# Long convolution and wavelet layer: where the residual of the last addition comes from

**Profiler page.** How to read it: one execution, slowest core, us unless ns; L and a number is a source line. 1 busy time by engine, 2 the same in 40 slices (tenths; PEclk the granted TensorE clock), 3 DMA queues, 4 the chain that set the end, 5 groups by cost and what they waited for, 6 DMA issues and landing times.

```text
span 2208.7 us, 43821 instructions
## 1 busy us (share of the span) xinstructions
PE 2020.5 (91%) x16912; PEld 1847.9 (84%) x16912; DVE 1370.6 (62%) x1842; ACT 1207.9 (55%) x1796; POOL 1167.3 (53%) x772
## 2 busy tenths in 40 slices
PE   5999997999999998999999998899999999677655
PEld 4889997899899997899899998899999998566544
DVE  2225556766746666776756667766656666788744
ACT  1335555666555555666645555666645555556433
POOL 0004445666545555666635555666635555677633
PEclk9999999999999999999999999999999999999889
DMA  5775552444565553344475554244465554011122
GB/s 162 189 201 166 157 156 53 119 126 127 157 185 167 164 164 91 92 133 125 137 200 160 164 164 125 75 125 131 128 194 167 165 164 116 20 44 44 52 77 86
DMA packets 214939, 291.12 MB, mean 132 GB/s; under 512 B 16721, under 2 KB 148305, under 8 KB 214737
## 3 DMA queue, kind: packets, MB, share of 16 engines
q1 hardware_dynamic: 214736, 288.33, 45.8%
HBM read 220.89 MB, written 67.37 MB: 131 GB/s over the span
## 4 chain that ended last, share of the span: by engine, by line
PE 77%; DVE 9%; POOL 5%; issue 4%; DMA 3%; ACT 2%; DVEq 0%; SPq 0%; POOLq 0%; ACTq 0%
PE ps L268 11%; PE ps L307 11%; PE ps L325 10%; PE ps L259 9%; PE ps L279 9%; PE ps L334 6%; PE ps L258 5%; PE ps L270 5%; PE ps L294 5%; PE ps L295 4%; PE ps L316 4%; DVE mixed L468 3%; POOL both L535 3%; DMA img<-in_x 3%; DVE cols L482 2%
## 5 line engine op out<-in xcount | busy, mean ns | idle before, releaser
L541 POOL TENSOR_TENSOR turned<-coef,turned 128x512 fp32r<-128x512 f32 x256 | 366.2, 1430 | 630.4 <-ACT turned L392 630.4
L528 POOL TENSOR_TENSOR mixed<-mixed,t_sb 128x1024 f32<-128x1024 f32 x256 | 487.8, 1906 | 256.5 <-ACT mixed L383 256.5
L451 DVE SCALAR_TENSOR_TENSOR conv<-img,bias_sb,ps 128x256 f32<-128x256 f32 x512 | 223.2, 478 | 522.1 <-PE ps L270 522.1
L371 ACT COPY coef<-ps 128x512 f32<-128x512 f32 x256 | 155.6, 608 | 558.1 <-PE ps L279 558.1
L535 POOL TENSOR_TENSOR both<-mixed 128x512 f32<-128x512 f32 x256 | 326.3, 1275 | 145.1 <-DVE mixed L468 145.1
L462 DVE TENSOR_TENSOR mixed<-ps,v_sb 128x1024 f32<-128x1024 f32 x256 | 312.2, 1220 | 64.8 <-POOL both L535 49.4
L259 PE MATMUL ps<-toep_x,img 128*128 128x128 f32 x2048 | 337.1, 277 | 16.2 <-DMA img<-in_x 8.4
L468 DVE SCALAR_TENSOR_TENSOR mixed<-mixed,signs 128x1024 f32<-128x1024 f32 x256 | 347.2, 1356 | 0.0
L307 PEld LDWEIGHTS ps<-mix,spec 64*128 64x128 f32 x4096 | 253.6, 190 | 109.6 <-issue 91.7
L307 PE MATMUL ps<-mix,spec 64*128 64x128 f32 x4096 | 303.0, 288 | 29.3 <-DVE mixed L462 18.5
L268 PE MATMUL ps<-toep_y,rows 128*128 128x256 f32 x1024 | 327.5, 402 | 0.2 <-DVE conv L451 0.2
(11 more groups left out here) (37 smaller groups left out, 2711.4 us busy)
## 6 DMA issues: line engine op xcount, KB each, us to landing
toep_y<-taps_dram SPq DMA_DIRECT2D x256, 256.0 KB, 4.1
img<-in_x SPq DMA_DIRECT2D x128, 512.0 KB, 4.9
out<-done SPq DMA_DIRECT2D x256, 256.0 KB, 4.2
img<-in_x SPq DMA_DIRECT2D x128, 256.0 KB, 3.8
toep_x<-taps_dram SPq DMA_DIRECT2D x128, 256.0 KB, 3.5
toep_x<-taps_dram SPq DMA_DIRECT2D x128, 128.0 KB, 3.1
v_sb<-in_v_tab SPq DMA_DIRECT2D x1, 512.0 KB, 5.3
t_sb<-in_tau_tab SPq DMA_DIRECT2D x1, 512.0 KB, 6.1
```

The lines of the kernel that those rows point to most:

```text
L528: G.tensor_tensor(v, v, t_sb[:, h * ITEMS + q, :].unsqueeze(2).to_broadcast([P, 16, CH]), ALU.subtract).then_inc(diff_ready, 1)
L541: G.tensor_tensor(turned[:, v % 2, 1, :, :, :].rearrange("p c b (g r) -> p c (b g) r", r=2), coef[:, h, :, :, 2 * cp:2 * cp + 2, :].rearra ...
```

**Timings so far.**

- median of 3 runs: 2212.51 us (2210.28 to 2214.13)
- the profiled execution: 2210.48 us, span 2208.7 us
- mean granted TensorE clock: 0.985
- TensorE matmul busy (PE): 2020.5 us, 91%
- VectorE (DVE): 1370.6 us, 62%
- ScalarE (ACT): 1207.9 us, 55%
- GpSimd (POOL): 1167.3 us, 53%
- DMA: 291.12 MB, mean 132 GB/s; the main queue's packets take 45.8% of 16 engines' span

**Computes.**

```python
# layer 0; hx, hy come from a small network with sines, one row per channel
k = einsum('ijk,imk->ijmk', hx, hy)[0].transpose(2, 0, 1)     # x: (4, 64, 256, 256)
y = irfft2(rfft2(x, s=(512, 512)) * rfft2(k, s=(512, 512)) / 512, s=(512, 512))[..., :256, :256]
x = y + x * bias[:, None, None]
# layer 1
f1 = haar2d(x)
acc = zeros_like(f1)
for i in range(2):
    f4 = einsum('bchw,oc->bohw', f1 * v[i], conv_w[i])
    acc = acc + sign(f4) * relu(abs(f4) - tau[i])
out = haar2d(acc, inverse=True) + x
```

**Change tried.** The residual no longer goes through the transform. Each convolution result is written to a tensor in memory as soon as it is there, and read back into one of three buffers a step before the inverse unit's last matmul is taken; the final copy from PSUM becomes an addition. The four transposes of each item and the addition that gathered them are gone; GpSimd's sum of the branches is written straight into `coef`, and the scale writes its result in another order of columns for that. The last matmul of the inverse gets the bank of its own that the transposes had, and each batch takes 70 steps in place of 71.

```diff
-STEPS = 64 + 71 * BATCH + 8
+STEPS = 64 + 70 * BATCH + 8
...
-            inv_at[end + 10 + j] = b * 2 * UNITS + j
+            inv_at[end + 9 + j] = b * 2 * UNITS + j
...
-        spec = sb("spec", [P, 4, 2, SIDE])
+        spec = sb("spec", [P, 2, 2, SIDE])
+        resid = sb("resid", [P, 3, 2, SIDE])
...
-        both = sb("both", [P, 512])
...
+        conv_dram = nc.dram_tensor("conv_dram", [N_UNITS, P, 2, SIDE], f32, kind="Internal")
...
+            def keep_conv(u):
+                sp.wait_ge(conv_ready, u + 1)
+                sp.dma_start(conv_dram[u], conv[:, u % 2, :, :]).then_inc(kept[u % 2], 16)
+
+            def load_resid(v):
+                after(sp, done_ready, v - 2)
+                sp.wait_ge(kept[v % 2], 16 * (v // 2 + 1))
+                sp.dma_start(resid[:, v % 3, :, :], conv_dram[v]).then_inc(resid_loaded[v % 3], 16)
...
+                    keep_conv(fwd_at[step])
                 if step - 1 in inv_at:
                     store(inv_at[step - 1])
+                if step + 1 in inv_at:
+                    load_resid(inv_at[step + 1])
...
-            def haar_cols(k, inverted):
+            def haar_cols(k):
...
-                after(pe, done_ready, inverted)
...
-            def turn_spec(k):
-                after(pe, thresholded, k)
-                v = ps[:, B_TURN, :].rearrange("p (r b m) -> p r b m", r=2, b=NBLK)
-                for g in range(2):
-                    for qb in range(NBLK):
-                        last = nc.tensor.transpose(v[:, g, qb, :], spec[:, k % 4, g, qb * P:(qb + 1) * P], eye[:, :])
-                last.then_inc(turn_psum, 1)
...
-            def inv_rows(v, spectra):
+            def inv_rows(v):
                 pe.wait_ge(cols_ready, v + 1)
-                after(pe, spec_ready, spectra)
                 after(pe, done_ready, v)
                 for part in range(2):
-                    last = mm(ps[:, B_SPEC, :], inv_blk[:, :], cols[:, part, :, :].rearrange("p c w -> p (c w)"),
+                    last = mm(ps[:, B_DONE, :], inv_blk[:, :], cols[:, part, :, :].rearrange("p c w -> p (c w)"),
                               start=part == 0, stop=part == 1)
...
-                if step - 2 in item_at:
-                    turn_spec(item_at[step - 2])
...
-                after(act, turn_psum, k - 3)
+                after(act, mix_psum, k - 1)
...
             def take_conv(u):
...
+                if u >= 2:
+                    dve.wait_ge(kept[u % 2], 16 * (u // 2))
...
             def scale(k):
                 dve.wait_ge(mix_psum, k + 1)
-                after(dve, both_ready, k - 2)
-                V.tensor_tensor(mixed[:, k % 3, :].rearrange("p (r c) -> p r c", c=CH),
-                                ps[:, B_MIX:B_MIX + 2, :].rearrange("p g (r c) -> p (g r) c", c=CH),
-                                table(v_sb, k), ALU.mult).then_inc(scaled, 1)
+                after(dve, thresholded, k - 2)
+                _, h, q = item_place(k)
+                V.tensor_tensor(mixed[:, k % 3, :].rearrange("p (m g c) -> p g m c", g=2, c=CH),
+                                ps[:, B_MIX:B_MIX + 2, :].rearrange("p g (m c) -> p g m c", c=CH),
+                                v_sb[:, h * ITEMS + q, :].rearrange("p (g m) -> p g m", g=2).unsqueeze(3).to_broadcast([P, 2, 8, CH]),
+                                ALU.mult).then_inc(scaled, 1)
...
-            def gather(k):
-                _, h, q = item_place(k)
-                dve.wait_ge(both_ready, k + 1)
-                dve.wait_ge(turn_psum, k + 1)
-                view = "p (r b m) -> p r b m"
-                V.tensor_tensor(coef[:, h, :, 2 * q:2 * q + 2, :, :].rearrange("p b g c r -> p r b (g c)"),
-                                ps[:, B_TURN, :].rearrange(view, r=2, b=NBLK), both[:, :].rearrange(view, r=2, b=NBLK),
-                                ALU.add).then_inc(thresholded, 1)
...
-                V.tensor_copy(done[:, v % 2, :, :].rearrange("p c w -> p (c w)"), ps[:, B_SPEC, :]).then_inc(done_ready, 1)
+                dve.wait_ge(resid_loaded[v % 3], 16 * (v // 3 + 1))
+                V.tensor_tensor(done[:, v % 2, :, :].rearrange("p c w -> p (c w)"), ps[:, B_DONE, :],
+                                resid[:, v % 3, :, :].rearrange("p c w -> p (c w)"), ALU.add).then_inc(done_ready, 1)
...
             def add_branches(k):
                 pool.wait_ge(soft_ready, k + 1)
-                after(pool, thresholded, k)
-                v = mixed[:, k % 3, :].rearrange("p (g i m c) -> p i g m c", g=2, i=PAR, m=4)
-                G.tensor_tensor(both[:, :].rearrange("p (m g c) -> p g m c", m=4, g=2), v[:, 0], v[:, 1],
-                                ALU.add).then_inc(both_ready, 1)
+                _, h, q = item_place(k)
+                v = mixed[:, k % 3, :].rearrange("p (i r b n) -> p i r b n", i=PAR, r=2, b=NBLK)
+                G.tensor_tensor(coef[:, h, :, 2 * q:2 * q + 2, :, :].rearrange("p b g c r -> p r b (g c)"), v[:, 0], v[:, 1],
+                                ALU.add).then_inc(thresholded, 1)
```

More of the change, by code:

```diff
@@ L37, in last_forward_step @@
 def last_forward_step(b):
-    return 64 + 71 * b
+    return 64 + 70 * b
 def schedule():
@@ L57, in conv_wavelet_kernel @@
 def conv_wavelet_kernel(nc, x, net_tab, bias,
-                        mix_t, v_tab, tau_tab, norm_tab, rows_tab, fwd_tab, inv_tab, blk_tab, eye_tab, out):
+                        mix_t, v_tab, tau_tab, norm_tab, rows_tab, fwd_tab, inv_tab, blk_tab, out):
     f32 = mybir.dt.float32
@@ L78, in conv_wavelet_kernel @@
         inv_blk = sb("inv_blk", [P, P], f32r)
-        eye = sb("eye", [P, P])
         mix = sb("mix", [P, PAR * CH])
@@ L107, in conv_wavelet_kernel @@
         taps = spec[:, 0, :, :].rearrange("p a b -> p (a b)")
-        inv_in = both[:, :].rearrange("p (b w) -> p b w", b=NBLK)
+        inv_in = resid[:, 0, :, :]
         blk_in = done[:, 0, 0, 0:P]
@@ L112, in conv_wavelet_kernel @@
         taps_dram = nc.dram_tensor("taps_dram", [2 * CH, PAD], f32, kind="Internal")
-        B_SPEC, B_ROWS, B_CONV, B_COEF, B_MIX, B_COLS, B_TURN = 0, 1, 2, 3, 4, 6, 7
+        conv_dram = nc.dram_tensor("conv_dram", [N_UNITS, P, 2, SIDE], f32, kind="Internal")
+        B_SPEC, B_ROWS, B_CONV, B_COEF, B_MIX, B_COLS, B_DONE = 0, 1, 2, 3, 4, 6, 7
         net_loaded = sem("net_loaded")
@@ L128, in conv_wavelet_kernel @@
         y_loaded = [sem(f"y_loaded{s}") for s in range(2)]
+        kept = [sem(f"kept{s}") for s in range(2)]
+        resid_loaded = [sem(f"resid_loaded{s}") for s in range(3)]
         stored = [sem(f"stored{s}") for s in range(2)]
@@ L140, in conv_wavelet_kernel @@
         mix_psum = sem("mix_psum")
-        turn_psum = sem("turn_psum")
         scaled = sem("scaled")
@@ L145, in conv_wavelet_kernel @@
         soft_ready = sem("soft_ready")
-        both_ready = sem("both_ready")
         thresholded = sem("thresholded")
@@ L156, in conv_wavelet_kernel @@
         done_ready = sem("done_ready")
-        N_CONST = 11
+        N_CONST = 10
         def after(eng, s, n):
@@ L163, in after @@
                 eng.wait_ge(s, n)
-        def upto(at, step):
-            return max((at[t] + 1 for t in range(step, step - 80, -1) if t in at), default=0)
         block = ctx.enter_context(nc.Block())
@@ L173, in _ @@
             half = lambda t, a, n: t[a * 64:a * 64 + n]
-            loads = [(rows_fwd[:, :], rows_tab), (fwd[:, :, :], fwd_tab), (inv_in, inv_tab), (blk_in, blk_tab), (eye[:, :], eye_tab),
+            loads = [(rows_fwd[:, :], rows_tab), (fwd[:, :, :], fwd_tab), (inv_in, inv_tab), (blk_in, blk_tab),
                      (half(mix, 0, CH), mix_t), (half(mix, 1, CH), mix_t),
@@ L306, in mix_channels @@
                             r = slice(gp * CH, (gp + 1) * CH)
-                            last = mm(v[:, gp, :, g, qb, :], spec[r, k % 4, g, qb * P:(qb + 1) * P], mix[r, :],
+                            last = mm(v[:, gp, :, g, qb, :], spec[r, k % 2, g, qb * P:(qb + 1) * P], mix[r, :],
                                       start=True, stop=True)
                 last.then_inc(mix_psum, 1)
-            def turn_spec(k):
-                after(pe, thresholded, k)
-                v = ps[:, B_TURN, :].rearrange("p (r b m) -> p r b m", r=2, b=NBLK)
-                for g in range(2):
-                    for qb in range(NBLK):
-                        last = nc.tensor.transpose(v[:, g, qb, :], spec[:, k % 4, g, qb * P:(qb + 1) * P], eye[:, :])
-                last.then_inc(turn_psum, 1)
             def inv_cols(v):
@@ L339, in _ @@
                 if step + 1 in item_at:
-                    haar_cols(item_at[step + 1], upto(inv_at, step - 2))
+                    haar_cols(item_at[step + 1])
                 if step + 1 in fwd_at:
@@ L343, in _ @@
                 if step - 1 in inv_at:
-                    inv_rows(inv_at[step - 1], upto(item_at, step + 1))
+                    inv_rows(inv_at[step - 1])
                 if step + 1 in item_at:
@@ L375, in take_spec @@
```

(35 more changed lines are left out.)

**Estimate beforehand.** The prediction took TensorE to bound the kernel where the change acts. Its terms summed as 2212.5 - 96 - 27 - 5 + 15 = about 2100 us, with a range of 2068 to 2150 us.

**Effect.** Faster: a run takes 4.0% less time than it did.

The kernel after takes 2122.14 us (2120.53 to 2126.67), the kernel before 2211.4 us on the same chip: a ratio of 0.9598 (95% interval 0.958 to 0.9616), 89 us less. The profiled execution has a span of 2120.3 us, 88.4 us less than before.

The account below looks back on a forecast made before the run.

Parts of the forecast that it names:

- 0.43 us back for each of 223 items, 96 us: Overlapped stage: TensorE regains the four transposes' 0.43 us per item, 223 of 256 items, 96 us if nothing else takes over.
- The last stage: forecast 27 us: Behind the last forward step: gather and its wait for transposes leave the scale-to-scale loop, 0.8 us off 33 steps, 27 us.
- The dropped steps: forecast 5 us: Ends of batches: the four dropped steps give back 5 us in all.
- The traffic: forecast 15 us: Opening and steps of each batch without items: 134 MB of added transfers hold up TensorE, charged 15 us.
- expected 0.97 there: Opening forward stage: 768 KB per step become 1024, and the transfers' share rises from 0.73 to 0.97.
- the few steps between batches: Steps of each batch without items: share rises from 0.70 to 0.98, transfers hold up TensorE, within the 15 us charged.
- a share of 0.77 to 0.82 with room left: Items, inverse and long forward units overlapping: 1280 KB per step become 1792, share 0.55 becomes 0.77, about 0.82 at faster pace.
- strongest way to a slower kernel: Transfers cannot pass 197 GB/s: long steps 9.3 us for 8.2, 106 us more over 96, near 2290 us; slower 0.07.

**Why the time fell by 89 us and not by 112.**

The main cause: the four transposes per item were work on the engine that bounds the kernel. With the transposes alone taken out of the old kernel (the residual is then missing from its result), gather, traffic and schedule unchanged, it took 2155.3 us in place of 2209.8, 54 of the 89 us. In steps with a long forward unit the step fell by 0.43 us, the time that the transposes had occupied in TensorE's timeline. The forecast of 2100 us named this cause and its size per item; the measured 2122.14 lies in its range, 22 us above. That it came so near is in part luck: the transposes gave about 40 us less than forecast, and the batch changes, where the forecast saw 5 us, gave 15 more.

**The term that was mis-sized: 0.43 us back for each of 223 items, 96 us.** Measured: 43 us in the stretches where items run beside long forward units, 12.5 beside short ones, and in the batch changes, where few or no forward units run, none (with the transposes alone gone these took 4 us more), 56 in all. In steps with a short forward unit only 0.17 of the 0.43 us came through. The transposes had stood between the Haar matmuls and the inverse's row matmuls and had covered a chain of three operations on other engines: ScalarE's copy of the coefficients (0.61 us), its copy of the inverse's columns (0.59), VectorE's remainder (0.69). Without them TensorE is ready for the inverse's row matmuls before the chain is done and waits. In the kernel before, the chain ended 0.26 us ahead of these matmuls, less than the 0.43 us that were taken out, and no wait stood on their line. A long unit hides the chain with twice the row matmuls of the convolution: there, in the kernel after, it ends 0.65 us ahead (648.03 and 648.68 us).

That this chain is the cause, and not the added traffic, two runs show. Without the added transfers the short stretches took 530.7 us, as with them (530.6). With the two copies of ScalarE swapped, and nothing else, they took 506.5, and the kernel 2082.98 us. The copy of the columns had its data earlier (in the swapped kernel it starts 0.9 us ahead of the other), but stood in ScalarE's queue behind one that was waiting for later matmuls. The Trainium skill, in "Perfetto Trace Analysis", section "Tensor Engine Instruction (MATMUL, LD_WEIGHTS)", says that ScalarE, VectorE and GpSimd are strict FIFO; the trace agrees, with ScalarE idle for 2.57 us ahead of the coefficients' copy and the columns' copy starting only behind it, at 445.20 us, though its matmuls had ended at 443.77.

**The last stage: forecast 27 us, measured 24, put together otherwise.** The forecast took 0.8 us off each of 33 steps behind the last forward unit, as the gather and its wait for the transposes left the loop. Over 25 steps the stretch fell from 150.9 to 139.7 us, 0.45 each. In the step that was followed, the gather's place of 0.60 us went out of the loop, but the soft threshold behind it ran into GpSimd's remainder for the inverse, which starts just ahead of it, and ended 1.1 us behind that operation's end in both kernels. So part of what it was moved forward it now waits: 2.35 us in place of 2.10. Where it starts ahead of the same operation, in a step of the overlapped stage, it takes 1.22 us and GpSimd's operation 1.88 in place of 1.3. The Trainium skill's page "SBUF — State Buffer", section "SBUF: two separate sides", says that a VectorE operation with two inputs in SBUF and a GpSimd operation that reads SBUF share a port pair, and that the one which starts first holds it for the whole instruction; this operation has two such inputs, and the trace agrees with these numbers, though no run took GpSimd's work away, so this cause is not shown by a run.

Behind the last item's scale 12.8 us went. About 3 are the dropped step. About 5 are the clock: the kernel before ran five inverse steps there at 4.33 us in place of 3.09, with a granted clock of 0.54, close to the lower of the two levels (1.2 of 2.4 GHz), and the kernel after ran one. The windows, before:

```profile
2090.00:2113.00 23.00, 15.49 (x55) 12.99 (x56) 7.42 (x12) 5.60 (x10) 6.80 (x6) 0.54 0.15 57
```

and the same place after, in two windows:

```profile
1998.00:2010.00 12.00, 6.29 (x30) 5.21 (x30) 10.79 (x9) 5.34 (x9) 10.84 (x8) 0.86 0.39 132
2010.00:2032.00 22.00, 11.80 (x70) 9.70 (x70) 10.45 (x16) 7.85 (x15) 11.60 (x9) 1.00 0.50 168
```

Both kernels had come there with TensorE waiting for VectorE, up to 2.80 us at a time before and 2.59 after. The change did not aim at this, and why the low clock lasted longer in the one was not tested; with the transposes alone gone there were three such steps, with ScalarE's copies swapped two. The other 5 us or so lie in the steps in which the last items are finished, and were not told apart.

**The dropped steps: forecast 5 us, measured about 8; the batch changes gained 20 in all.** The forecast named the four dropped steps and nothing else for the batch changes. Taking 71 steps per batch in the new kernel brought back 17.4 us in the steps without items and gave 11.5 in those with items, so the dropped step itself is worth 6 us there, and 3 at the end. By the table of steps, with 70 of them the forward units of the next batch begin one step earlier beside the items, so most of a step moves from the one stretch into the other. The other 14 of the 20 are there with 71 steps as well (219.7 us with items, 233.8 before), and not with the transposes alone gone (237.7). They belong to the rest: no gather in VectorE's queue, the branches' sum written straight into the coefficients, a bank of its own for the inverse's last matmul. These were not told apart.

**The traffic: forecast 15 us, measured 8 to 12.** The write and the read back, 134 MB, cost 10.5 us of the time (2111.6 us without them, and so without the residual; 8 us by the ratios to the kernel before, 11.6 by the start of the first item in the two traces). Most of it lies in the opening, where forward units run alone: the first item started at 170.8 to 173.9 us in the three kernels with these transfers and at 159.2 to 162.7 in the three without. TensorE waited longer for images there (15.5 us against 10.0 without the transfers), while the DMA engines' share rose from about 0.7 to 0.83 and 0.86. The forecast expected 0.97 there, from 768 KB per step becoming 1024; the opening's units in fact move 640 KB (256 of image, 128 and 256 of filter taps), which become 896, and by the same sum 1.02. The share stayed below both, with the transfers at 238 to 253 GB/s in place of 190. The forecast had the transfers hold up the few steps between batches too; these took 109.6 us with them and 109.6 without. Beside long forward units it expected a share of 0.77 to 0.82 with room left, and 0.78 was measured. Its strongest way to a slower kernel, that the transfers could not pass 197 GB/s, did not come about: in the long stretches they ran at 245 GB/s with TensorE busy throughout.

**What to carry to other kernels.**

Work taken off the engine that bounds a kernel is worth its time only as far as the next chain behind it allows: before counting it, look in each kind of step at what the removed work was covering, and at how long the chain from the matmul ahead of it to the matmul behind it takes on the other engines. Here the chain ended 0.26 us ahead of its matmul with no wait listed, and 0.43 us of cover were taken away. Where a removal pays unevenly, look for an engine that holds a ready operation behind a waiting one in its queue; changing the order of two copies was worth another 39 us here.

**What the runs showed of the hardware.**

The DMA engines carried 253 GB/s at a busy share of 0.86 and 245 at 0.78. With 46% more traffic the transfers that the kernel had before took 0.3 to 0.9 us longer from issue to landing (medians of 3.8 to 5.4 us in place of 3.1 to 4.9). The opening, where TensorE then waited longer for images, paid about 8 us; the long stretches took 816.5 us with the added transfers and without.

VectorE's soft threshold took 1.22 or 2.35 us, the same instruction on the same sizes, by whether it started 0.46 us ahead of an operation of GpSimd or 0.02 us behind it. In the last stage taking 0.60 us out of the loop ahead of it made the step only 0.34 us shorter; that the meeting with GpSimd's operation is the reason is read from the trace and not shown by a run.
